# Row normalisation through a ring of eight, gate products from tile 20, and one-hots in batches of four

## The edit

The normalised rows go through a ring of eight buffers instead of two, and VectorE makes all 32 row tiles before it touches the weights; ScalarE makes four rows ahead of its first degree sum, and then four rows for three adjacency tiles. The transposes and gate products run from tile 20, three row tiles after each adjacency tile, instead of from tile 14, two after each. GpSimd's load of b0 comes after all 32 rows, and the product that needs it after tile 21. The one-hots of four pairs are made by three VectorE operations over the four together, with two sets of buffers; all pairs of the first choice come before those of the second. The rows of x for the mean are loaded again in smaller steps, and in the experts' block the second slot's transposes stand in the middle of the first slot's first layer.

```diff
 MIDDLE_RING = 4
-PSUM_HOTS = 40
 MORE_PAIRS = 2 * MAX_PAIRS
 ROW = D + E
-HOTS = 8
+HOTS = 4
+XN_RING = 8
...
     sum_lo = w("sum_lo", [P, DC, SWEEP], F16)
+    xn_ring = Region(SUM_AT, w.at)("xn_ring", [P, XN_RING, D], F32)
     SUMS_END = w.at
...
     w = Region(SUM_AT, SUMS_END)
-    row_hot = [w(f"row_hot{i}", [P, P], F16) for i in range(HOTS)]
-    blk_hot = [w(f"blk_hot{i}", [P, BLOCKS], F16) for i in range(HOTS)]
+    row_hot = [w(f"row_hot{i}", [P, HOTS, P], F16) for i in range(2)]
+    blk_hot = [w(f"blk_hot{i}", [P, HOTS, BLOCKS], F16) for i in range(2)]
     chosen16 = [w(f"chosen16{k}", [P, NT, E], F16) for k in range(2)]
...
     lack_ps = pb[5][:, 0:BLOCKS]
+    same_blk = [pb[k][:, 0:HOTS * BLOCKS].rearrange("p (q b) -> p q b", b=BLOCKS) for k in (4, 3)]
     inside = pb[0][:, 0:NT * E].rearrange("p (n e) -> p n e", e=E)
...
-    XT_FROM, ROWS_OUT_AT, ROWS_OUT_LAST = 14, 4, 20
+    XT_FROM, XT_EACH, ROWS_OUT_AT, ROWS_OUT_LAST = 20, 3, 4, 20
     PIECES = ((0, 2), (2, 6), (8, 8), (16, 8), (24, 8))
...
-            def split_row(n, i):
+            def split_row(n):
                 pool.wait_ge(sem("hid_hi_ready"), n + 1)
-                pool.tensor_tensor(feat0[:, n, 1, 0:LAST], xn[:, i, 0:LAST], feat0[:, n, 0, 0:LAST], ALU.subtract
+                pool.tensor_tensor(feat0[:, n, 1, 0:LAST], xn_ring[:, n % XN_RING, 0:LAST], feat0[:, n, 0, 0:LAST], ALU.subtract
                                    ).then_inc(sem("hid_lo_ready"), 1)
...
             pool.sem_inc(sem("hid_lo_ready"), 2)
-            for n in range(2 * G):
-                split_row(n, n % 2)
+            for n in range(NT):
+                split_row(n)
             pool.wait_ge(sem("weights_loaded"), 16 * len(weights))
...
             pool.tensor_copy(w0s[:, 0, DC - 1, D:D + 1], ident[:, LAST % P:LAST % P + 1]).then_inc(sem("pick_set"), 1)
+            pool.wait_ge(sem("w0_centred"), 1)
+            pool.dma_start(w_f[LAST % P:LAST % P + 1, 0, DC - 1, :], b0.rearrange("(a n) -> a n", a=1)).then_inc(sem("b0_loaded"), 16)
             pool.wait_ge(sem("zrow_set"), 1)
...
             pool.dma_start(x_rows[T:, :], zrow[:, 0:D]).then_inc(sem("spare_zeroed"), 16)
-            pool.wait_ge(sem("w0_centred"), 1)
-            pool.dma_start(w_f[LAST % P:LAST % P + 1, 0, DC - 1, :], b0.rearrange("(a n) -> a n", a=1)).then_inc(sem("b0_loaded"), 16)
-            for n in range(2 * G, NT):
-                split_row(n, n % 2)
             pool.wait_ge(sem("spare_zeroed"), 32)
...
                 load_x_again(m)
-            for n in range(G):
+            for n in range(2 * G):
                 low_row(n)
...
                     store_pair(n - 1)
-            for m in range(G, G + G // 2):
-                load_x_again(m)
-            for n in range(G, 2 * G):
-                low_row(n)
-                if n % 2:
-                    store_pair(n - 1)
-            for m in range(G + G // 2, 2 * G):
-                load_x_again(m)
+                    load_x_again(G + n // 2)
...
                 for n in range(at, at + tiles):
-                    v.wait_ge(sem("hid_lo_ready"), n + 1)
-                    v.tensor_scalar(xn[:, n % 2, :], agg[:, n, :], mv0[:, n, 0:1], r[:, n:n + 1], ALU.subtract, ALU.mult
+                    if n >= XN_RING:
+                        v.wait_ge(sem("hid_lo_ready"), n + 1 + 2 - XN_RING)
+                    v.tensor_scalar(xn_ring[:, n % XN_RING, :], agg[:, n, :], mv0[:, n, 0:1], r[:, n:n + 1], ALU.subtract, ALU.mult
                                     ).then_inc(sem("xn_ready"), 1)
...
-            for g in range(3):
+            for g in range(len(PIECES)):
                 row_factors(g)
...
             centre_weights()
-            row_factors(3)
-            rows(3)
-            row_factors(4)
             split_unit(0)
-            rows(4)
-            split_w0()
             split_unit(1)
...
                     take_w0T()
+                    split_w0()
                 if n == 18:
...
-            for q in range(2 * NT):
-                n, k, i = q // 2, q % 2, q % HOTS
-                if q >= HOTS:
-                    v.wait_ge(sem("inverse_used"), q - HOTS + 1)
-                numbers = count_ps if q < PSUM_HOTS else count16[:, :]
-                v.tensor_scalar(row_hot[i][:, :], numbers, row[:, k, n:n + 1], None, ALU.is_equal
+            def over_pairs(numbers):
+                return numbers.unsqueeze(1).broadcast_to([P, HOTS, numbers.shape[1]])
+
+            def over_columns(values, n, columns):
+                return values[:, n:n + HOTS].unsqueeze(2).broadcast_to([P, HOTS, columns])
+
+            BATCHES = 2 * NT // HOTS
+            for q in range(BATCHES):
+                k, n, i = q // (NT // HOTS), q % (NT // HOTS) * HOTS, q % 2
+                if q >= 2:
+                    v.wait_ge(sem("inverse_used"), (q - 1) * HOTS)
+                v.tensor_tensor(row_hot[i][:, :, :], over_pairs(count_ps), over_columns(row[:, k, :], n, P), ALU.is_equal
                                 ).then_inc(sem("hot_ready"), 1)
-                v.tensor_scalar(blk_hot[i][:, :], numbers[:, 0:BLOCKS], blk[:, k, n:n + 1], val[:, n:n + 1],
-                                ALU.is_equal, ALU.mult).then_inc(sem("hot_ready"), 1)
-                if q == 4 * HOTS:
+                st.link(v.tensor_tensor(same_blk[i], over_pairs(count_ps[:, 0:BLOCKS]), over_columns(blk[:, k, :], n, BLOCKS), ALU.is_equal))
+                v.tensor_tensor(blk_hot[i][:, :, :], same_blk[i], over_columns(val, n, BLOCKS), ALU.mult).then_inc(sem("hot_ready"), 1)
+                if q == BATCHES // 2:
                     v.wait_ge(sem("exp_ready"), 1)
...
                     v.tensor_tensor(mix[:, :, :], score, mix[:, :, :], ALU.add).then_inc(sem("mix_ready"), 1)
-                if q == 3 * HOTS:
+                if q == BATCHES // 2 - 2:
                     st.link(v.tensor_copy(slots_f, slots_i[:, :]))
...
                 a.wait_ge(sem("xn_ready"), n + 1)
-                a.copy(feat0[:, n, 0, 0:LAST], xn[:, n % 2, 0:LAST]).then_inc(sem("hid_hi_ready"), 1)
+                a.copy(feat0[:, n, 0, 0:LAST], xn_ring[:, n % XN_RING, 0:LAST]).then_inc(sem("hid_hi_ready"), 1)
...
-            row_roots(0)
-            for n in range(2):
-                high_row(n)
-            row_roots(1)
-            for n in range(2, G):
-                high_row(n)
+            def next_high_rows(n, until):
+                for n in range(n, until):
+                    starts = [at for at, tiles in PIECES]
+                    if n in starts:
+                        row_roots(starts.index(n))
+                    high_row(n)
+
+            next_high_rows(0, 4)
             for j in range(NT):
+                next_high_rows(min(NT, 4 + j * 4 // 3), min(NT, 4 + (j + 1) * 4 // 3))
                 add_degree(0, j)
-                if j < 12:
-                    if j in (0, 4, 8):
-                        row_roots(2 + j // 4)
-                    high_row(G + 2 * j)
-                    high_row(G + 2 * j + 1)
-                if j == 13:
+                if j == 23:
                     a.wait_ge(sem("b0_loaded"), 16)
...
                     last.then_inc(sem("wg_sum_ready"), 1)
-                if j == 16:
+                if j == 21:
                     pe.wait_ge(sem("b0_loaded"), 16)
...
                     last.then_inc(sem("w0T_ps_ready"), 1)
-                if j == 28:
+                if j == 30:
                     pe.wait_ge(sem("w0T_ready"), 1)
...
                 weight_work(j)
-                if XT_FROM <= j < XT_FROM + NT // 2:
-                    if j == XT_FROM:
-                        pe.wait_ge(sem("ident16_ready"), 1)
-                        pe.wait_ge(sem("wgx_ready"), 3)
-                    for n in (2 * (j - XT_FROM), 2 * (j - XT_FROM) + 1):
+                if j == XT_FROM:
+                    pe.wait_ge(sem("ident16_ready"), 1)
+                    pe.wait_ge(sem("wgx_ready"), 3)
+                if j >= XT_FROM:
+                    for n in range((j - XT_FROM) * XT_EACH, min(NT, (j - XT_FROM + 1) * XT_EACH)):
                         transpose_row(n)
...
                             gate_row(n - 1)
-                if j == XT_FROM + NT // 2:
-                    gate_row(NT - 1)
+            gate_row(NT - 1)
             for s in range(1, NS):
...
             for q in range(2 * NT):
-                pe.wait_ge(sem("hot_ready"), 2 * q + 2)
-                pe.matmul(pb[2][:, 0:BLOCKS], row_hot[q % HOTS][:, :], blk_hot[q % HOTS][:, :], start=(q == 0), stop=(q == 2 * NT - 1)
+                if q % HOTS == 0:
+                    pe.wait_ge(sem("hot_ready"), q // HOTS * 2 + 2)
+                i, m = q // HOTS % 2, q % HOTS
+                pe.matmul(pb[2][:, 0:BLOCKS], row_hot[i][:, m, :], blk_hot[i][:, m, :], start=(q == 0), stop=(q == 2 * NT - 1)
                           ).then_inc(sem("inverse_used"), 1)
...
-            def first_layer(s, i):
+            def first_layer(s, i, meanwhile=None):
```

(12 more changed lines are left out.)

## The program it belongs to

```python
x = x + gnn0(layernorm(x), adj, W, b)       # A @ (h @ W + b) / deg[:, None], A = adj != 0, deg = column sums of A
x = x + moe(layernorm(x))                   # gate -> top 2 of 8 experts; gelu(h @ W1 + b1) @ W2 + b2, weighted
x = x + gnn1(layernorm(x), adj, W, b)       # relu(D^-1/2 (A + I) D^-1/2 h @ W.T + b)
x = x + shift_step(layernorm(x))            # one-hot fields, shifts, added one-hots
```

## The kernel as it stood

| what | value |
|---|---|
| median of three runs | 1108.67 us |
| the profiled execution: its own time, its span | 1106.47 us, 1104.5 us |
| TensorE matmuls busy | 969.2 us (88%) |
| VectorE busy | 569.1 us (52%) |
| ScalarE busy | 406.5 us (37%) |
| GpSimd busy | 357.2 us (32%) |
| mean granted TensorE clock | 0.939 of full speed |

### One profiled run, no edit

How to read it: one execution, slowest core, us unless ns; L and a number is a source line. 1 busy time by engine, 2 the same in 40 slices (tenths; PEclk the granted TensorE clock), 3 DMA queues, 4 the chain that set the end, 5 groups by cost and what they waited for, 6 DMA issues and landing times. The chain is left out here.

```text
span 1104.5 us, 22260 instructions
## 1 busy us (share of the span) xinstructions
PE 969.2 (88%) x6724; PEld 630.4 (57%) x6725; DVE 569.1 (52%) x1723; ACT 406.5 (37%) x826; POOL 357.2 (32%) x416
## 2 busy tenths in 40 slices
PE   4649999999943499999999999999918999999993
PEld 1225444444521278989898989989813444444541
DVE  5633411216579765656566665656516525160754
ACT  3483666758678232323333232323202201010111
POOL 3310000012456424545454545455425320020110
PEclk9879999999975599999999999999968999999997
DMA  9556889899798322323232323232339987876770
GB/s 350 200 189 217 268 298 327 297 334 362 279 314 267 114 57 46 53 43 53 43 54 43 56 42 57 42 54 43 54 62 382 409 294 269 309 238 195 231 264 33
DMA packets 91266, 200.01 MB, mean 181 GB/s; under 512 B 13328, under 2 KB 47120, under 8 KB 91088
## 3 DMA queue, kind: packets, MB, share of 16 engines
q1 hardware_dynamic: 69248, 164.17, 43.0%
q0 software_dynamic: 17792, 31.02, 14.5%
q10 hardware_dynamic: 4176, 4.19, 1.1%
HBM read 176.41 MB, written 22.94 MB: 180 GB/s over the span
## 5 line engine op out<-in xcount | busy, mean ns | idle before, releaser
L927 PE MATMUL bank<-adj_f,feat 128*128 128x512 f16 x1024 | 245.0, 394 | 22.9 <-DMA adj_f<-in_adjT 22.9
L1206 ACT ACTIVATE act_f<-bank,b_sb 128x256 f32<-128x256 f32 x304 | 127.6, 471 | 291.5 <-PE bank L1151 291.5
L1151 PE MATMUL bank<-rT,experts 128*128 128x256 f16 x1824 | 208.3, 275 | 3.5 <-DVE rT L1219 3.5
L1172 PE MATMUL bank<-experts,act_h 128*128 x1824 | 205.3, 273 | 1.4 <-DVE y_f L1251 1.4
L1151 PEld LDWEIGHTS bank<-rT,experts 128*128 x1824 | 179.8, 99 | 26.0 <-issue 4.0
L1172 PEld LDWEIGHTS bank<-experts,act_h 128*128 128x128 f16 x1824 | 176.9, 98 | 21.5 <-issue 1.7
L1069 POOL DMA_INDIRECT x_rows<-y,token x76 | 121.8, 1603 | 194.2 <-DVE y L1258 166.3
L927 PEld LDWEIGHTS bank<-adj_f,feat 128*128 128x128 f16 x1024 | 97.8, 97 | 151.4 <-issue 21.4
L1591 PE MATMUL bank<-adj_g,feat 128*128 128x512 f16 x768 | 179.6, 387 | 0.0
L809 ACT ACTIVATE spent<-adj_f 128x1024 f16<-128x1024 f32 x128 | 135.1, 1055 | 40.8 <-DMA adj_f<-in_adjT 35.0
L1591 PEld LDWEIGHTS bank<-adj_g,feat 128*128 128x128 f16 x768 | 73.8, 96 | 93.7 <-issue 0.3
(11 more groups left out here) (259 smaller groups left out, 937.0 us busy)
## 6 DMA issues: line engine op xcount, KB each, us to landing
adj_f<-in_adjT SPq DMA_DIRECT2D x128, 512.0 KB, 6.2
adj_g<-in_adjT SPq DMA_DIRECT2D x72, 512.0 KB, 5.9
adj_early<-in_adjT SPq DMA_DIRECT2D x24, 512.0 KB, 6.8
adj_g<-in_adjT SPq DMA_DIRECT2D x48, 256.0 KB, 3.2
unit_f<-in_W SPq DMA_DIRECT2D x16, 512.0 KB, 7.5
stage<-in_W SPq DMA_DIRECT2D x12, 512.0 KB, 7.3
x_ring<-in_x POOLq DMA_DIRECT2D x16, 256.0 KB, 7.5
x_rows<-agg SPq DMA_DIRECT2D x4, 1024.0 KB, 10.4
```

The source lines that it names most:

```text
L927: last = pe.matmul(mine(s)[ib * DC + c][:, :], feat0[:, j, h, c * P:(c + 1) * P], adj_0[j % RING][:, ib * HALF_SWEEP:(ib + 1) * HALF_SWEEP ...
L1151: last = pe.matmul(pb[2 + q][:, k * SLOT:(k + 1) * SLOT], w1_part(e * DC + (f // FQ * W2_UNIT0 + c), wh)[:, (f % FQ) * P:(f % FQ + 1) * P] ...
L1172: last = pe.matmul(pb[6 + r][:, 0:D], act_h[i][:, ah, f, r * P:(r + 1) * P], experts[:, ds(e * DC + (W2_UNIT0 + f // UH), 1), wh, (f % UH) ...
L1206: last = a.activation(act_f[q][:, k, :], pb[2 + q][:, k * SLOT:(k + 1) * SLOT], ACT.Gelu, bias=b1_sb[:, ds(e * FC + (2 * q + k), 1)], scal ...
```

## Measured

The edit saved 2.9% of the run time.

The changed kernel took 1076.39 us (median of four runs, 1074.76 to 1077.55), the kernel before 1108.74 us (four runs): a ratio of 0.9713 with a 95% interval of 0.97 to 0.9726, or 32.35 us less. The forecast was 1079.5 us. The two profiled executions differ by less: 1077.18 us with a span of 1075.2 us against 1106.47 us with a span of 1104.5 us, 29.3 us. The traces can explain these 29.3 us; the other 3 us of the medians lie in executions without a trace.

What follows compares the result with a forecast made beforehand. TensorE was taken as bound by its feeding in the first sweep and itself the bound in later sweeps. Savings of 19.5 + 6 + 2.6 + 1 = 29 us gave 1079.5 us, between 1072 and 1092.

Steps and rivals of the forecast that it cites:

- The second long wait: First sweep: TensorE's 13.18 us wait for the first transposed tile, behind VectorE's last rows; predicted to go.
- The first sweep: TensorE, bound by what it is fed, would end this sweep at 99 us instead of 118.5, 19.5 us less.
- The 4 us of new waits: First sweep: estimated cost of the new order, first copies behind the weights' work and b0 loaded behind all rows.
- The 2 us for the gate sums: End of first sweep: gate sums now end behind the last tile and the second sweep waits 2 us for them.
- the transposes and gate products: First sweep on TensorE: nearly all of these cost about 18 us between 69.80 and 116.73, and they stay.
- The one-hots: VectorE after routing: sixteen batches of about 1.6 us plus about 4 us other work, 30 instead of 36, 6 us less.
- ScalarE's last weights might end the block: End of the one-hot block: ScalarE's work on the last weights may end it instead; no size given.
- The second slot's wait: Start of the experts: the second slot's wait of 2.63 us goes, counted as 2.6 us.
- The earlier loads of x: Loads of x made earlier may give 1 us.
- The rival, ScalarE holding the ring at each group's root: First sweep: late roots stall ring and tile loads, half pace returns, costing 30 us, about 1112; slower side's chance 0.03.

## Afterwards

### Why the prediction held, and where its terms were off

The main cause is the order of VectorE's and ScalarE's work in the first sweep, together with the later place of TensorE's gate products. Before, VectorE turned to the weights in the middle of the rows and waited there for TensorE's tile 10, ScalarE waited for rows and so did not free adjacency buffers, and TensorE stood still for 8.57 us; later it waited 13.18 us for its first transposed tile. With all else as before, the kernel with the new first sweep alone took 1088.96 us instead of 1108.67, 19.7 us less of a total of 32.35. The chain of the first wait, in the waits of the first 100 us of the kernel before (who waited, for what: total, times, longest; SPq issues the tile loads):

```profile
SPq L316 <- ACT spent L809: 45.2, 16, 12.6
```

```profile
ACT norm L800 <- DVE norm L482: 15.7, 4, 9.2
```

```profile
DVE wgc L530 <- PE bank L961: 4.8, 1, 4.8
```

The loads wait 12.6 us for ScalarE, ScalarE 9.2 us for VectorE's variances, VectorE 4.8 us for TensorE's product of the gate weights. The ring of eight without the new order left this chain as it was: TensorE stood still for the same 8.57 us, ScalarE waited up to 11.8 us and VectorE 8.0 us.

The second long wait, of 13.18 us, was put down in the prediction to VectorE's last rows. That is about half of it. The last row ended at 62.8 us; then VectorE waited 4.23 us for ScalarE's cast of the weights w0, worked on weights until 69.3 and only then took the transposed tile. The change moves the work on w0 behind the eleventh transposed row tile. With the ring of eight alone it stayed, and its wait grew to 5.82 us: VectorE's last row came 5.3 us earlier, but the first transposed tile was taken only 3.7 us earlier (65.6 instead of 69.3).

- **The first sweep, forecast at 19.5 us: measured at 19.7.** The second sweep was to start at 99 us and starts at 99.16. Three kernels tell what in it counts. The ring of eight without the new order gave 3.8 us (1104.83). The new order with a ring of two gave all but 5.3 us (1081.65 against 1076.39). With the gate products from tile 14 instead of 20 the new order lost 6.8 us (1083.16), since TensorE then asks for the weights at 44.6 us and VectorE has them at 51.4. Of the sweep's 19.7 us, order and later tile together are thus worth 14.4 us without the deeper ring, and order and ring together 12.9 us without the later tile; the order of the rows without either was not run. The three work together: the ring lets VectorE finish the rows about 10 us ahead (49.7 instead of 59.3), and the later tile is where TensorE meets it with a wait of 0.30 us.
- **The 4 us of new waits in it: the sum was near, one item was not.** I had put down first copies held up by the weights' work and the load of b0. The first was 0.30 us. The one for b0 was 2.39 us and brought half pace with it, eight matmuls in 2.91 us instead of 1.97; a later tile's copy, behind weights' work of VectorE, cost 0.97 us, which makes 4.6 us. The 2 us for the gate sums behind the last tile were 1.66 us. That 99 us were met to 0.2 us is in part luck: the fifth tile started 1.15 us later than in the kernel before, and the transposes and gate products cost about 17 us by my estimate (99.16 less 25.20, 28 tiles of 1.81 us and these waits) where 18 had been put down.
- **The one-hots, forecast at 6 us: mis-sized by 1 us or a little more.** I took a batch at 1.6 us and it is 1.54, and I took 36 to 30 us where the traces show 36.3 to 28.9. With the single pairs put back the kernel took 7.0 us more (1083.42). Some 1.9 us of the gain come from one single one-hot that had waited for GpSimd, which the forecast had not seen (it stands below). That ScalarE's last weights might end the block was right in kind and cost 1.0 us: of VectorE's 7.4 us, 6.4 reached the experts.
- **The second slot's wait, forecast at 2.6 us: measured at 3.15** with the old order put back (1079.54). Its trace shows the 2.62 us wait and 0.4 us more in slower matmuls around it. The size of this second part changes with the execution, since TensorE's first matmuls after the long wait ahead of the experts run at the lower clock for a time that differs: 24 of them took 5.30 us in the changed kernel's trace and 4.10 us in that of the kernel with the gate products from tile 14 (granted clock 0.54 and 0.71 over the eight microseconds from the first transposes). From the first transposes to the first second layer, eight traces have 19.0 to 20.6 us in the old order and 15.0 to 16.0 us in the new one.
- **The earlier loads of x, forecast at 1 us: this term missed.** VectorE's waits for x in the last sweep, 8.70 and 1.00 us before, are gone in the trace, but the first one-hot comes only 0.2 us earlier than the second sweep's start explains (19.6 against 19.4). Behind the shorter wait stands TensorE, which hands over those rows at half pace in both kernels (granted clock 0.57 from 311 to 315 us before and 0.62 from 292 to 296 us after). They were not timed alone.
- **The rival, ScalarE holding the ring at each group's root: the hold exists, and the tile loads do not stop for it.** VectorE waits 3.39 and 3.00 us for the roots of the last two groups, and ScalarE then 1.73 us for the first row of each of three groups. From 25.20 to 56.5 TensorE has no wait; the eight adjacency buffers carry it. What the hold does to the last rows, and so to GpSimd's load of b0 behind them and the wait of 2.39 us, no run shows. The price that the prediction gave it does not add up: 30 us on 1079.5 are 1109.5, and not 1112.

```profile
45.12 0.20 DVE L477 RECIPROCAL norm<-norm 128x8 f32<-128x8 f32 x1 [3.00 <-ACT norm L796]
```

```profile
35.24 0.41 ACT L800 CAST feat<-xn_ring 128x255 f16<-128x255 f32 x1 [1.73 <-DVE xn_ring L489]
```

The parts add to 19.7 + 7.0 + 3.15 = 29.9 us by medians, and 29.3 us by the two traces; the medians of both kernels differ by 32.35. Of the rest of 2.5 us, 1.5 us lie in which runs are compared: with each kernel set against the kernel before of its own runs the parts are 19.7, 7.8 and 3.9 us, together 31.4. The last microsecond is not settled: single runs lie up to 2.4 us away from their median, and the x loads were not taken alone.

TensorE's clock after its waits is what made short waits dearer. In the twelve microseconds from 57 to 69 of the kernel before, with TensorE idle throughout, the granted clock was 0.58 of full speed; in the changed kernel it was 1.00 from 25 to 56 and 0.87 on the mean from 57 to 65, around the b0 wait: TensorE was busy and at the upper of its two levels (2.4 GHz) before that wait, and at the lower (0.50, 1.2 GHz) from 63 to 66, right behind it.

```profile
57.00:69.00 12.00, 0.00 (x0) 0.00 (x0) 5.20 (x9) 11.26 (x23) 5.18 (x8) 0.58 0.63 195
```

```profile
25.00:56.00 31.00, 30.74 (x138) 13.20 (x139) 23.17 (x76) 27.45 (x64) 16.31 (x23) 1.00 0.78 305
57.00:65.00 8.00, 5.31 (x53) 3.12 (x51) 2.39 (x6) 6.01 (x10) 1.21 (x3) 0.87 1.01 350
```

(The columns are the stretch, its length, the busy time of TensorE, its weight loads, VectorE, ScalarE and GpSimd, the granted clock, the DMA share and GB/s.) The Trainium skill, "TensorE: Matmul & The Clock Gate", section "What's actually happening", has the lower of two clocks as the default state that activity releases; these rows agree, and so do eight matmuls that took 3.57 us after the waits of the kernels with the ring of two and with the gate products from tile 14, and 1.97 us a few tiles later.

### What to carry to other kernels

When an engine that feeds the critical one has two duties, look at which of them it does while the other is due: here the new order and the later gate products were worth 14.4 us without the deeper ring, and the ring 3.8 us without them. A deeper ring pays when it lets the producer finish early and turn to its next duty, and the consumer's first request for that duty should be placed by the trace at the time when it is ready. Where many small operations make one-hots from PSUM, three wide ones over four pairs beat eight narrow ones even with more columns (0.38 us a pair instead of 0.53); against narrow ones that read float16 from SBUF (0.38 us a pair) they gain nothing by themselves. And look at what else the block waits for, which may now end last.

### What the runs showed of the hardware beyond that

**A one-hot read from SBUF waited for GpSimd.** The kernel with single pairs reads the counts from PSUM for 40 pairs and from SBUF for 24. Its second one-hot from SBUF took 2.15 us, where its like take 0.29, and it ended with GpSimd's subtraction; these rows are of the changed kernel with the single pairs put back:

```profile
339.98 2.12 POOL L440 TENSOR_TENSOR experts<-stage,experts 128x1024 f16<-128x1024 f32 x1
340.00 2.15 DVE L750 TENSOR_SCALAR blk_hot<-count,blk,val 128x80 f16<-128x80 f16 x1
342.06 0.24 DVE L748 TENSOR_SCALAR row_hot<-count,row 128x128 f16<-128x128 f16 x1
342.23 0.29 DVE L750 TENSOR_SCALAR blk_hot<-count,blk,val 128x80 f16<-128x80 f16 x1
342.44 0.24 DVE L748 TENSOR_SCALAR row_hot<-count,row 128x128 f16<-128x128 f16 x1
```

The kernel before has the same 2.15 us. The batches, which read PSUM first, have no operation over 0.69 us, so about 1.9 us of the one-hots' gain of 7.4 us on VectorE is this wait. The rest is the 40 pairs that read PSUM: a single pair takes 0.53 us there and 0.38 us in a batch, which makes about 6 us. A pair that reads SBUF takes 0.38 us singly too (342.06 to 342.44). Single pairs that all read SBUF, once GpSimd is done, were not tried. The Trainium skill, "SBUF — State Buffer", section "Who interferes with whom", says that VectorE in a mode that uses two ports and GpSimd exclude each other for a whole instruction; the rows agree, the later one ending with the earlier one.

**Columns and a fixed part.** The batch's operation of 512 columns takes 0.69 us and that of 320 takes 0.49: 0.20 us for 192 columns, 1.04 ns each, and about 0.16 us that does not depend on them (0.49 less 320 times 1.04 ns). Per pair the batch works through 288 columns instead of 208, but in three quarters of an operation instead of two, and takes 0.38 us instead of 0.53 (where the single pair reads PSUM).

**A small load behind large ones.** b0's 1 KB took 5.8 us to land in the stretch from 50 to 66, where ten loads of 512 KB were issued and the DMA engines were busy most of the time (share 1.01 from 57 to 65). Loads issued in the stretch: tensor, queue, count, KB, median us to landing.

```profile
adj_f<-in_adjT SPq DMA_DIRECT2D x8, 512.0 KB, 9.1
...
w_f<-in_b POOLq DMA_DIRECT2D x1, 1.0 KB, 5.8
```

It was issued at 56.41, after GpSimd's last row; issued earlier it might take the 2.39 us wait away, which was not tried.
